# Half-block weight loads from two queues, and a new order of weight turns, value groups and weight products in a sandwich block on eight cores

**Profiler page.** How to read it: one execution, slowest core, us unless ns; L and a number is a source line. 1 busy time by engine, 2 the same in 40 slices (tenths; PEclk the granted TensorE clock), 3 DMA queues, 4 the chain that set the end, 5 groups by cost and what they waited for, 6 DMA issues and landing times.

```text
span 128.2 us, 2657 instructions; the slowest of 8 cores (127.2 to 128.2 us)
## 1 busy us (share of the span) xinstructions
PE 120.9 (94%) x909; PEld 114.1 (89%) x909; DVE 94.2 (73%) x317; ACT 88.9 (69%) x236; POOL 49.4 (39%) x84
## 2 busy tenths in 40 slices
PE   6999799999999999999999999999999999999950
PEld 6876599988889999999999989999899999999940
DVE  0768267586896989586887899899774687964993
ACT  4047345777697899889895885865958865798510
POOL 6400000080233646465646475515600275249200
PEclk9999999999999999999999999999999999999999
DMA  3899996091000000000000000000000000001001
GB/s 87 163 228 281 311 310 179 2 314 22 5 5 0 0 0 5 0 0 0 0 5 3 0 0 3 0 5 3 0 0 0 5 0 0 0 0 43 5 0 41
DMA packets 7773, 6.49 MB, mean 51 GB/s; under 512 B 560, under 2 KB 6736, under 8 KB 7760
## 3 DMA queue, kind: packets, MB, share of 16 engines
q1 hardware_dynamic: 7616, 6.26, 18.5%
q10 hardware_dynamic: 144, 0.07, 0.2%
HBM read 6.06 MB, written 0.26 MB: 49 GB/s over the span
## 4 chain that ended last, share of the span: by engine, by line
PE 79%; DMA 9%; DVE 6%; ACT 2%; SPq 1%; issue 1%; POOL 1%; DVEq 0%
PE bank L525 14%; PE bank L527 14%; PE bank L526 13%; PE bank L805 10%; DMA vp_mid<-in_w_qkv 9%; PE bank L642 6%; PE bank L611 6%; PE bank L854 4%; PE bank L838 3%; PE bank L658 2%; PE bank L599 1%; PE bank L621 1%; DVE work L1301 1%; DVE late L1474 1%; PE bank L748 1%
## 5 line engine op out<-in xcount | busy, mean ns | idle before, releaser
L987 ACT ACTIVATE work<-work,neg_max 128x512 f32<-128x512 f32 (+3 forms) x32 | 17.7, 555 | 8.3 <-DVE neg_max L1301 8.3
L438 POOL TENSOR_SCALAR work<-work,row_inv 128x512 f32<-128x512 f32 (+3 forms) x32 | 17.0, 536 | 16.8 <-DVE row_inv L1309 16.8
L1061 ACT ACTIVATE vu<-bank,b 128x256 f32<-128x256 f32 x32 | 14.1, 476 | 4.4 <-PE bank L527 4.4
L805 PE MATMUL bank<-w,vu 128*128 128x128 f32 x116 | 16.4, 276 | 0.0
L1301 DVE CUSTOM_DVE_ANT_0 work<-bank,work 128x512 f32<-128x512 f32 (+3 forms) x32 | 14.9, 481 | 1.8 <-POOL work L429 1.5
L805 PEld LDWEIGHTS bank<-w,vu 128*128 128x128 f32 x116 | 14.7, 191 | 0.2
L1474 DVE SCALAR_TENSOR_TENSOR late<-bank,qu_t,late 128x128 f32<-128x128 f32 x40 | 11.5, 344 | 3.2 <-PE bank L805 3.1
L1245 DVE TENSOR_TENSOR p_lo<-bank,p_hi 128x384 fp32r<-128x384 f32 (+2 forms) x26 | 12.2, 491 | 1.1 <-ACT p_hi L999 1.0
L642 PE MATMUL bank<-ident,work 128*128 128x128 f32 x80 | 11.9, 275 | 0.1
L999 ACT ACTIVATE p_hi<-bank 128x384 fp32r<-128x384 f32 (+2 forms) x26 | 10.8, 455 | 0.5 <-PE bank L642 0.3
L423 POOL TENSOR_TENSOR rstd<-var_eps,half_power 128x2 f32<-128x2 f32 x7 | 4.9, 704 | 15.8 <-DVE var_eps L1219 15.6
(11 more groups left out here) (177 smaller groups left out, 373.2 us busy)
## 6 DMA issues: line engine op xcount, KB each, us to landing
work<-in_w_qkv SPq DMA_DIRECT2D x2, 512.0 KB, 7.4
w<-in_w_qkv SPq DMA_DIRECT2D x2, 512.0 KB, 12.8
late<-in_eW SPq DMA_DIRECT2D x1, 960.0 KB
w<-in_eW SPq DMA_DIRECT2D x1, 960.0 KB
vp_mid<-in_w_qkv SPq DMA_DIRECT2D x1, 512.0 KB, 11.1
vp_last<-in_w_qkv SPq DMA_DIRECT2D x1, 512.0 KB, 11.8
late<-in_w_out SPq DMA_DIRECT2D x1, 512.0 KB, 13.4
x_in<-in_x SPq DMA_DIRECT2D x1, 256.0 KB, 3.1
```

The source lines that it names most:

```text
L438: g.tensor_scalar(probs(u, c), probs(u, c), row_inv[:, c:c + 1], 1.0, ALU.mult, ALU.mult).then_inc(s["row_normed"], 1)
L805: last = mm(YE_BANK[k % len(YE_BANK)][:, tile(t)], hidden[:, e, tile(t)], w2[:, e, :], start=True, stop=True)
L987: a(probs(u, c), probs(u, c), ACT.Exp, bias=neg_max[:, c:c + 1], scale=-1.0, accum_out=row_sum[:, c:c + 1]).then_inc(s["row_exped"], 1)
L1061: a(hidden[:, e, 0:w], HID_BANK[k % len(HID_BANK)][:, 0:w], ACT.Relu, bias=b1[:, e:e + 1]).then_inc(s["hid_ready"], 1)
```

**Old kernel.**

| | before |
|---|---|
| time, median of 3 runs | 129.75 us (129.75 to 129.91) |
| the profiled execution's own time | 129.96 us |
| its span, slowest core (all cores) | 128.2 us (127.2 to 128.2) |
| PE busy | 120.9 us, 94% of the span |
| DVE, ACT, POOL busy | 94.2, 88.9, 49.4 us |
| chain that ended last | PE 79%, DMA 9% (all of it the load of qu), DVE 6%, ACT 2% |
| granted TensorE clock on this core | 1.00 |

**Computes.**

```python
# per batch element: x is 512 x 128, 8 heads of 128
qu, ku, vu, q, k, v = split(layernorm(x) @ w_qkv)        # w_qkv 128 x 6144
la = where(i >= j, 0, sigmoid(scale * qu @ ku.T))
su = la (by blocks of 128 keys) @ vu
scores = where(i >= j, scale * q @ k.T, -inf) - silu(su)
o = softmax(scores) @ v @ w_out
x = x + layernorm(o)
# then: 15 experts plus a shared one, hidden 128, top 3 of the softmax router
x = x + layernorm(shared(y) + sum_top3(gate * expert(y)))   # y = layernorm(x)
```

**Change tried.** The loads of qu, ku and vu become halves (left and right 512 columns), each with a semaphore of its own. SyncE issues x, the left halves of vu and qu, their right halves, then k and the rest; ScalarE, once six constants of GpSimd are made, issues ku's halves, q and v. `TURNS` gives a new order of the ten turned halves (left of ku, left of qu, right of ku, right of qu, then q, k, v). The first turn stands between the two halves of the tokens' transposes. Value groups, turns and products are interleaved in another way, banks are assigned anew, and `project_u(0)` and `project_q(0)` move ahead of products 2 and 5. The orders on ScalarE and VectorE follow.

```diff
@@ -230,7 +230,7 @@
         w1_hi, w1_lo = sb("w1_hi", [P, EA, D], F32R), sb("w1_lo", [P, EA, D], F32R)
         w2 = sb("w2", [P, EA, D])
         w2_flat = w2[:, :, :].rearrange("p e n -> p (e n)")
-        w_raw = dict(ku=work[:, 5 * 1024:6 * 1024], vu=work[:, 6 * 1024:7 * 1024], qu=vp_whole[MID_TILE][:, :],
+        w_raw = dict(vu=work[:, 5 * 1024:6 * 1024], qu=work[:, 6 * 1024:7 * 1024], ku=vp_whole[MID_TILE][:, :],
                      q=vp_whole[LAST_TILE][:, :], k=w2_flat[:, 0:1024], v=w2_flat[:, 1024:2048])
         b1_raw, b1 = sb("b1_raw", [P, D]), sb("b1", [P, EA])
         b2 = sb("b2", [P, D])
@@ -265,7 +265,7 @@
         b_rows, b_pt = bank[4:6], bank[6:8]
         N_VALUES = 16
-        VALUE_BANK = [0, 2, 3, 6, 1, 0, 3, 0, 7, 0, 4, 5, 1, 7, 6, 0]
+        VALUE_BANK = [0, 2, 3, 0, 2, 0, 2, 1, 7, 0, 4, 5, 1, 7, 6, 0]
         VALUES_V = [1, 3, 5, 7] + list(range(8, 15))
         VALUES_A = [0, 2, 4, 6, 15]
         XT_BANK = [b_q, b_pt[1]]
@@ -294,7 +294,7 @@
             stats_made mv_made var_made rstd_made att_normed x1_ready x1n_ready yt_made yhi_made ylo_made y_joined
             logits_made logits_shifted gates_exped route_step cw_ready
             cwt_made cwt_moved bias_made bias_moved hid_made hid_ready ye_made ye_added ye_weighed shared_added shared_joined ffn_normed ffn_centred result_ready tile_ready last_ye last_root last_rstd eps_made""".split()
-        s = {n: ctx.enter_context(nc.semaphore(n)) for n in names + ["w_vu_right"] + ["w_" + n for n in QKVS]}
+        s = {n: ctx.enter_context(nc.semaphore(n)) for n in names + ["w_qu_right", "w_ku_right", "w_vu_right"] + ["w_" + n for n in QKVS]}
         def p_blocks(dst, src, u, slots):
@@ -340,9 +340,26 @@
         block = ctx.enter_context(nc.Block())
         xv = x.rearrange("(t p) d -> p t d", p=P)
         ov = out.rearrange("(t p) d -> p t d", p=P)
-        order = ["ku", "qu", "q", "k", "v"]
-        products = [("mu", 1, 0), ("mq", 2, 3), ("wv", 4, None)]
-        PRODUCT_BANK = [2, 3, 0, 1, 6, 7]
+        order = ["qu", "ku", "q", "k", "v"]
+        products = [("mu", 0, 1), ("mq", 2, 3), ("wv", 4, None)]
+        TURNS = [(1, 0), (0, 0), (1, 1), (0, 1), (2, 0), (2, 1), (3, 0), (3, 1), (4, 0), (4, 1)]
+        HALVED = ["qu", "ku", "vu"]
+        SP_LOADS = [("vu", 0), ("qu", 0), ("vu", 1), ("qu", 1), ("k", None)]
+        ACT_LOADS = [("ku", 0), ("ku", 1), ("q", None), ("v", None)]
+        def load_place(n, half):
+            at, size = (half * 512, 512) if n in HALVED else (0, 1024)
+            return w_raw[n][:, at:at + size], w_qkv[:, QKVS[n] * 1024 + at:QKVS[n] * 1024 + at + size]
+        def loaded(n, half):
+            return s["w_" + n + ("_right" if half and n in HALVED else "")]
+        def turn_moved(n):
+            half = TURNS[n][1]
+            return ("wt_moved_v" if half else "wt_moved_a"), sum(h == half for _, h in TURNS[:n + 1])
+        PRODUCT_BANK = [1, 3, 3, 0, 6, 7]
         prod_dst = dict(mu=(mu_hi, mu_lo), mq=(mq_hi, mq_lo), wv=(wv_hi, wv_lo))
         N_CONSTS = 8
@@ -354,12 +371,9 @@
         @block.sync
         def _(sp):
             sp.dma_start(x_in[:, :, :], xv).then_inc(s["x_loaded"], 16)
-            pair = work[:, 5 * 1024:7 * 1024].rearrange("p (m n) -> p m n", m=2)
-            pair_in = w_qkv[:, QKVS["ku"] * 1024:(QKVS["vu"] + 1) * 1024].rearrange("p (m n) -> p m n", m=2)
-            sp.dma_start(pair[:, :, columns(0)], pair_in[:, :, columns(0)]).then_inc(s["w_vu"], 16)
-            sp.dma_start(pair[:, :, columns(1)], pair_in[:, :, columns(1)]).then_inc(s["w_vu_right"], 16)
-            for n in order[1:]:
-                sp.dma_start(w_raw[n], w_qkv[:, QKVS[n] * 1024:(QKVS[n] + 1) * 1024]).then_inc(s["w_" + n], 16)
+            for n, half in SP_LOADS:
+                home, source = load_place(n, half)
+                sp.dma_start(home, source).then_inc(loaded(n, half), 16)
             sp.dma_start(wo_raw[:, :, :], w_out.rearrange("(h p) n -> p h n", p=P)).then_inc(s["wo_loaded"], 16)
             sp.dma_start(w1_raw[:, 0:E, :], e_w1.rearrange("e d n -> d e n")).then_inc(s["ffn_loaded"], 16)
             sp.dma_start(w1_raw[:, E, :], s_w1).then_inc(s["ffn_loaded"], 16)
@@ -530,6 +544,9 @@
                 before = [n for n in range(k) if VALUE_BANK[n] == VALUE_BANK[k]]
                 if before:
                     wait_values(before[-1])
+                if k == 7:
+                    pe.wait_ge(s["prod_lo"], 1)
                 if k == 8:
                     pe.wait_ge(s["prod_lo"], 2 * len(products))
@@ -823,14 +840,13 @@
             def turn_weights(k):
-                m, half = k // 2, k % 2
-
-                pe.wait_ge(s["w_" + order[m] if m else "w_vu_right" if half else "w_vu"], 16)
+                m, half = TURNS[k]
+                pe.wait_ge(loaded(order[m], half), 16)
                 if k >= 4:
-
-                    pe.wait_ge(s["wt_moved_a" if k % 2 == 0 else "wt_moved_v"], (k - 4) // 2 + 1)
-                elif 4 + k in VALUE_BANK[:8]:
-                    wait_values(VALUE_BANK.index(4 + k))
+                    moved, count = turn_moved(k - 4)
+                    pe.wait_ge(s[moved], count)
                 if bank[4 + k % 4] is XT_BANK[1]:
                     pe.wait_ge(s["xt_moved"], 2)
                 for n in range(4):
@@ -843,11 +859,20 @@
                 _, left, right = products[k // 2]
                 half = k % 2
-                pe.wait_ge(s["wt_moved_v" if half else "wt_moved_a"], (left if right is None else max(left, right)) + 1)
+                for m in (left,) if right is None else (left, right):
+                    moved, count = turn_moved(TURNS.index((m, half)))
+                    pe.wait_ge(s[moved], count)
                 if right is None:
                     pe.wait_ge(s["wo_loaded"], 16)
-                if k < 4:
-                    wait_values(max(n for n in range(8) if VALUE_BANK[n] == PRODUCT_BANK[k]))
+                if k == 0:
+                    pe.wait_ge(s["xt_moved"], 1)
+                elif k == 1:
+                    wait_values(2)
+                elif k == 2:
+                    pe.wait_ge(s["prod_lo"], 2)
+                elif k == 3:
+                    wait_values(5)
                 for n in range(4):
                     h = half * 4 + n
                     rhs = wo_raw[:, h, :] if right is None else w_t[:, right, h * D:(h + 1) * D]
@@ -872,39 +897,41 @@
                 for t in range(lo, hi):
                     last = nc.tensor.transpose(XT_BANK[n][:, tile(t)], xn[:, t, :], ident[:, :])
                 last.then_inc(s["xt_made"], 1)
+                if n == 0:
+                    turn_weights(0)
             warm(KEEP_WARM[2])
-            turn_weights(0)
-            for k in range(4):
+            for k in range(3):
                 value_high(k)
-            value_rest(0)
-            value_rest(1)
+            for k in range(3):
+                value_rest(k)
+            value_group(3)
             turn_weights(1)
-            value_rest(2)
-            value_rest(3)
+            turn_weights(2)
+            multiply_weights(0)
+            turn_weights(3)
             value_group(4)
-            turn_weights(2)
-            turn_weights(3)
             value_group(5)
+            turn_weights(4)
+            multiply_weights(1)
+            turn_weights(5)
             value_group(6)
             value_group(7)
-            turn_weights(4)
-            turn_weights(5)
-            multiply_weights(0)
             turn_weights(6)
-            multiply_weights(1)
             turn_weights(7)
+            pe.wait_ge(s["prod_lo"], 2)
+            wait_values(6)
+            project_u(0)
             multiply_weights(2)
+            turn_weights(8)
             multiply_weights(3)
-            turn_weights(8)
             turn_weights(9)
-
-            pe.wait_ge(s["prod_lo"], 2)
-            project_u(0)
             multiply_weights(4)
+            pe.wait_ge(s["prod_lo"], 4)
+            wait_values(7)
+            project_q(0)
             multiply_weights(5)
-
-            pe.wait_ge(s["prod_lo"], 4)
-            project_q(0)
             pe.wait_ge(s["xt_moved"], len(HALVES))
             lookahead_logits(0)
@@ -1113,7 +1140,7 @@
             def move_weights(k):
                 act.wait_ge(s["wt_made"], k + 1)
-                a(w_t[:, k // 2, 0:512], bank[4 + k % 4][:, :], ACT.Copy).then_inc(s["wt_moved_a"], 1)
+                a(w_t[:, TURNS[k][0], 0:512], bank[4 + k % 4][:, :], ACT.Copy).then_inc(s["wt_moved_a"], 1)
             def product_high(k):
@@ -1142,28 +1169,34 @@
                 act.wait_ge(s["xlo_made"], n + 1)
                 a(xn_t[:, t], XT_BANK[n][:, t], ACT.Copy).then_inc(s["xt_moved"], 1)
+            act.wait_ge(s["consts_made"], 6)
+            for n, half in ACT_LOADS:
+                home, source = load_place(n, half)
+                act.dma_start(home, source).then_inc(loaded(n, half), 16)
             turned_high(0)
             value_weights_high(0)
```

(35 more changed lines are left out.)

**Estimate beforehand.** TensorE was taken to bind the kernel, with only the prologue up to value group 8 able to shrink. Terms 1.1 + 0.2 - 0.2 - 0.5 - 0.1 gave 0.5 us off: 129.2 us, range 128.4 to 130.2.

**Outcome.** Slower: a run takes 3.9% more time than it did.

The changed kernel took 135.11 us (134.81 to 135.39, 4 runs) beside 129.83 us: ratio 1.0393, 95% interval 1.0349 to 1.0437. It is 5.3 us slower, outside the range predicted.

A forecast was written before the change was run, and what follows sets the result against it.

The forecast's parts named there:

- The chain: Behind about 16 us TensorE works without a gap, so only a shorter prologue up to value group 8 gains, lastingly.
- The two old waits: TensorE's prologue idles, 0.85 us for qu and about 0.26 us for a bank VectorE empties; removing both gains 1.1 us.
- Vu's left half alone ahead of the values may bring their start forward; I count 0.2 us: At the value groups' start in the prologue: loading only vu's left half before them lets them begin 0.2 us earlier.
- way to the other side: Prologue: shared DMA engines make ku's left half late; start 1 us later, about 130.3 us; slower by over 0.2%: 0.23.
- The stalls of the new order: TensorE's prologue idles about 0.2 us before product 0, perhaps 0.1 before project_q, some 0.5 before value group 8.

**Why the prediction was wrong.**

**The main cause.** Splitting the weight loads over SyncE's and ScalarE's queues made some of them land late. On core 4, the slowest, ku's left half landed 8.2 us after its issue; TensorE stood still for 3.45 us and then ran at half clock. With all loads back in one queue, ku's left half first, and nothing else undone, 5.3 us of loss became 1.4 us (131.3 us, ratio 1.0108, 1.008 to 1.0136). The split loads alone, put into the old order, cost 3.3 us (133.18 us, ratio 1.0255). How much is due to the second queue and how much to the place in the queue was not tested apart: in the one queue the half at the head landed 3.6 to 4.2 us after its issue, but the second, vu's, was there only at 7.7 to 9.0 us.

**The account of one core.** On core 4, value group 8 started at 26.51 us before and at 32.41 after, 5.90 us later, and its span grew from 127.5 to 133.4 us, by the same 5.9. From value group 8 to the end it is 101.0 us in both, so what is lost ahead of it stays lost. It parts into three:

| term | how it is had | us |
|---|---|---|
| the first turn starts late | 7.77 to 9.88 | 2.1 |
| matmuls at the half clock | first turn to value group 8: 22.53, and 20.11 with the wait overfilled by dummy matmuls | 2.4 |
| the new order at full clock | 20.11 against 18.74 before | 1.4 |

Of the last 1.4 us, 0.75 are no loss of the new order: the second transposes now stand behind the first turn, so that the first value group follows it by 1.25 us at full clock, where it was 0.50 before. They belong to the late start. The order by itself costs some 0.6 us, its new stalls less the old waits.

**The chain was read rightly where TensorE binds.** The prediction said that only the prologue up to value group 8 counts and that a difference there lasts. The two 5.9 us above bear that out, with the sign reversed.

**The two old waits did go.** It expected 1.1 us back from the wait for qu (0.85 us) and for a bank (0.26 us). Neither stops TensorE in the changed kernel. But the other cores had less of that to give back before, 0.2 to 0.8 us; core 4 waited 0.36 us there. The time is that of the slowest core, so a wait on one core alone is worth only its distance to the next.

**The failed step: "Vu's left half alone ahead of the values may bring their start forward; I count 0.2 us".** Vu's left half did land in time, at 7.3 us. The value groups started 4.1 us later on core 4 (8.27 to 12.35), since they stand behind the first turn, and that waited for ku's left half in ScalarE's queue. The idea itself was sound: with the first turn moved behind four value groups they started at 7.6 to 7.8 us, before it was 8.0 to 8.5. The prediction had the late ku as its way to the other side, said what would be held (the transposes behind the first turn), and gave slower a chance of 0.23. The trace of before had a warning: on core 4 one queue alone kept the DMA engines busy for 87% of the time from 4 to 7 us and 96% from 7 to 10 us, so a second queue had little to add and could only share them. The Trainium skill says the same in "DMA: Bandwidth & Descriptors", section "Issuing engines are not separate DMA queues": loads from several engines run on the same 16 DMA engines and interleave. The traces agree: by 10 us two queues had moved 1.87 MB on core 4 and one had moved 1.85. Sharing is not all of it, as from 4 to 7 us the cores with the late half moved only 0.27 to 0.42 MB, and in the kernel before no core moved less than 0.43; the cause of that is open.

**The term that was missing: the clock.** The way to the other side was priced at about 130.3 us, a start 1 us later and the stalls (129.75 - 1.1 + 1.0 + 0.8 gives 130.45). The start of the first turn on core 4 was 2.1 us later, and in an idle of 3.45 us the granted clock fell from 1.00 to 0.50, where it stayed until 15 us. With 14 dummy matmuls in the wait, the first turn about as late (9.5 to 10.0 us), the kernel took 133.04 us in place of 135.11. An idle stretch of TensorE was priced as its own length; it costs its length and what the clock loses behind it.

**The stalls of the new order were underpriced.** The prediction had 0.2 us ahead of product 0, 0.1 ahead of project_q and 0.5 ahead of value group 8. Ahead of product 0 it was 0.25 us on core 4. The other two were 0.25 us (a product's end at 28.90 to 29.15) and 0.7 us (the end of the logits at 31.73 to 32.41). With all loads in one queue and product 5 ahead of project_q again, the stretch from product 0 to value group 8 fell from 14.63 to 13.74 us, and the time from 131.3 to 130.3 us (one run). The mechanism was right, and the sum of the three was 1.2 us where 0.8 was forecast.

**And it isn't one load.** With the first turn moved behind four value groups, seven cores took 128.7 to 129.4 us and one 132.3 us, as qu's right half landed there at 16.0 us; the two runs took 133.4 and 134.1 us. Which half is late differs by core and run. Why the engines finish a queue's first load after much of its later ones was not tested.

**What to carry to other kernels.**

Where the DMA engines are already busy for nine tenths of a stretch, don't count on a second queue to load faster: here it moved no more bytes and gave up the order of arrival, and a single queue with what is needed first at its head got most of the loss back. Before a matmul that waits for a load is moved ahead of work that doesn't, ask what stands behind it in TensorE's order. Price an idle stretch of several microseconds with the slower clock that follows it, and on several cores take the latest landing of any core, not the median.

**What the runs showed of the hardware.**

- ScalarE's queue had moved 0.80 MB by 10 us while its first load of 0.26 MB completed at 9.83 us: loads of one queue overlap, and a small load at the head isn't complete when its size has been moved.
- From 4 to 7 us the cores with a late first half moved 0.27 to 0.42 MB, the others 0.57 to 0.65 MB, in one execution of the changed kernel.
- Idle of 3.45 us was followed by about 5 us at half clock; the same wait filled with dummies kept the clock of the core at 1.00 and made the kernel 2.1 us faster. In the kernel with the first turn moved back, an idle of 2.50 us passed at 1.00, and the clock fell within 1 us after work had begun again. A wait of 1.06 us, in the kernel with one queue, was followed by a clock of 1.00.
- ScalarE's load of its activation table took 1.28 us. Before it ran from 0.80 us on; with no loads issued by ScalarE in the new code it ran only behind the first transposes (start at 6.6 to 7.6 us).
- A 128x128 matmul of two plain f32 operands took 0.22 us and counts as two in the profile; a turned 128x128 block took 0.11 us.
